# Score products of attention on two row tiles of 64 rows instead of the whole array

**Profiler page.** One profiled execution on the slowest core, in us unless ns is written; L12 is line 12 of the kernel. 1 busy time (PEld: TensorE's weight loads), 2 busy tenths in 40 slices (PEclk: granted clock), 3 DMA queues, 4 the chain that ended last, 5 costly groups with the idle time before them and its releaser, 6 DMA issues.

```text
span 615.0 us, 12999 instructions
## 1 busy us (share of the span) xinstructions
PE 540.7 (88%) x3929; PEld 501.6 (82%) x3929; DVE 409.6 (67%) x1091; ACT 342.6 (56%) x725; POOL 369.3 (60%) x449
## 2 busy tenths in 40 slices
PE   4789999998979879688878899879999999999990
PEld 2679999988979879688867778769999999999980
DVE  2557668896688887968776897434454676766561
ACT  2467777764766656646653544435555555555540
POOL 4546764794876967546537777765555555555330
PEclk9699999996999999979989999989999999999996
DMA  7201221220221032213314334322224765656254
GB/s 213 77 2 61 73 83 53 87 81 24 80 43 47 27 112 59 70 53 78 96 53 95 61 63 48 75 89 75 75 77 139 229 194 185 210 165 194 78 180 163
DMA packets 50017, 59.47 MB, mean 97 GB/s; under 512 B 8723, under 2 KB 43207, under 8 KB 49951
## 3 DMA queue, kind: packets, MB, share of 16 engines
q1 hardware_dynamic: 39840, 39.29, 20.9%
q0 software_dynamic: 9232, 18.77, 11.5%
q10 hardware_dynamic: 879, 0.58, 0.4%
HBM read 36.66 MB, written 22.22 MB: 96 GB/s over the span
## 4 chain that ended last, share of the span: by engine, by line
PE 66%; DVE 13%; issue 9%; DMA 6%; ACT 4%; SPq 2%; POOL 1%; ACTq 0%; DVEq 0%; POOLq 0%
PE pair L839 40%; PE pair L1013 11%; PE pair L885 4%; PE pair L1061 3%; PE pair L912 2%; DMA out<-x1s 2%; PE pair L1072 2%; DVE share L1148 2%; DVE prob L1245 2%; DVE rowmax L1233 1%; PE pair L961 1%; DMA lists<-list_scratch,block_at 1%; DMA wg_sb<-in_L_ffn_Wg 1%; DVE chosen L1111 1%; ACT probT L724 1%
## 5 line engine op out<-in xcount | busy, mean ns | idle before, releaser
L597 POOL DMA_INDIRECT y_scratch<-y_sb,scatter_at x71 | 69.8, 984 | 70.6 <-ACT y_sb L697 63.6
L1013 PE MATMUL pair<-vals,probT 128*128 128x136 f32 x640 | 91.2, 291 | 9.5 <-ACT probT L727 9.4
L1013 PEld LDWEIGHTS pair<-vals,probT 128*128 128x128 f32 x640 | 81.7, 196 | 12.1 <-ACT probT L727 11.9
L583 POOL DMA_INDIRECT xg<-xn_scratch,gather_at x71 | 69.6, 980 | 35.7 <-PE pair L912 26.1
L839 PE MATMUL pair<-w2hi,hThi 128*128 x284 | 85.1, 300 | 2.5 <-ACT y_sb L697 2.5
L1180 DVE TENSOR_TENSOR hTlo<-pair,hThi 128x512 fp32r<-128x512 f32 x71 | 49.1, 691 | 47.1 <-ACT hThi L703 46.9
L839 PE MATMUL pair<-w2hi,hTlo 128*128 x284 | 80.0, 282 | 0.0
L839 PE MATMUL pair<-w2lo,hThi 128*128 x284 | 79.6, 280 | 0.0
L1188 DVE TENSOR_TENSOR hsq<-pair,hrelu 128x512 f32<-128x512 f32 x71 | 49.1, 691 | 44.1 <-ACT hrelu L709 43.2
L656 POOL DMA_INDIRECT list_scratch<-meta,list_at x64 | 66.4, 1038 | 16.5 <-issue 15.0
L709 ACT ACTIVATE hrelu<-pair 128x512 f32<-128x512 f32 x71 | 42.5, 599 | 59.4 <-PE pair L839 59.3
(11 more groups left out here) (167 smaller groups left out, 1518.7 us busy)
## 6 DMA issues: line engine op xcount, KB each, us to landing
raw<-in_L_ffn_W SPq DMA_DIRECT2D x16, 512.0 KB, 4.0
ys<-y_scratch SPq DMA_DIRECT2D x32, 256.0 KB, 2.8
xs<-in_x SPq DMA_DIRECT2D x16, 256.0 KB, 4.7
x_scratch<-xs SPq DMA_DIRECT2D x32, 128.0 KB, 2.0
xn_scratch<-xn SPq DMA_DIRECT2D x32, 128.0 KB, 2.4
x1s<-x_scratch SPq DMA_DIRECT2D x32, 128.0 KB, 2.9
out<-x1s SPq DMA_DIRECT2D x32, 128.0 KB, 2.9
xg<-xn_scratch,gather_at POOLq DMA_INDIRECT x71, 3.1
```

What stands on the lines that cost most here:

```text
L583: pool.indirect_dma_start(xg[i % XG][:, :], None, xn2_dram[0:P * (FULL_AT if i < STARTS[1] else NT), :], bass.IndirectOffsetOnAxis(ap=gath ...
L597: pool.indirect_dma_start(y_dram[:, :], bass.IndirectOffsetOnAxis(ap=scatter_at[:, i:i + 1], axis=0), y_sb[i % YS][:, :], None).then_inc(d ...
L1013: mm = pe.matmul(v_bank[:, 0:UH * VW], probT[u % 2][:, i, :], vals[b % 2][:, c, i, :], start=(i == 0), stop=(i == KC - 1))
```

**Old kernel.**

- median of 3 runs: 616.41 us (609.94 to 622.8)
- the profiled execution: 616.79 us, span 615.0 us, granted clock 0.961
- TensorE matmul busy: 540.7 us (88%)
- VectorE busy: 409.6 us (67%)
- GpSimd busy: 369.3 us (60%)
- ScalarE busy: 342.6 us (56%)
- shares of the chain that ended last: TensorE 66%, VectorE 13%, issue 9%, DMA 6%, ScalarE 4%

**Reference program.**

```python
# x (4, 1024, 256), ctx (4, 77, 256); 16 heads of 16
Q, K, V = heads(layernorm(x) @ Wq + bq), heads(ctx @ Wk + bk), heads(ctx @ Wv + bv)
attn = softmax(einsum('bhqd,bhkd->bhqk', Q, K) / sqrt(16))
x = x + tanh(g_xattn) * (merge(attn @ V) @ Wo + bo)
xt = layernorm(x)                                   # 4096 rows
top_w, top_i = top_k(softmax(xt @ Wg), 2)           # of 8 experts, weights renormalised
h = square(relu(einsum('td,edh->teh', xt, W1)))     # 256 -> 512
out = x + tanh(g_ffn) * einsum('te,ted->td', combine, einsum('teh,ehd->ted', h, W2))
```

**Modification.** Where the columns of the first four heads are made, only rows 0 to 63 of queries and keys are contracted; for the last four heads only rows 64 to 127. The rows left out hold zeros in the keys. The order of the six matmuls changes as well: the two halves alternate, each into its own bank, where before the three passes of one half came first. The number of matmuls, their columns, the operands' types and every wait stay.

```diff
-                    for j in range(2):
-                        js = slice(j * QC, (j + 1) * QC)
-                        mm = three_pass(pair[u % 2][:, j, 0:QC],
-                                        lambda k: qThi[g % 2][:, c, qs], lambda k: qTlo[g % 2][:, c, qs],
-                                        lambda k: khi[b % 2][:, c, js], lambda k: klo[b % 2][:, c, js], 1)
+                    half = [slice(j * P // 2, (j + 1) * P // 2) for j in range(2)]
+                    for i, (q, k) in enumerate(((qThi, khi), (qThi, klo), (qTlo, khi))):
+                        for j in range(2):
+                            mm = pe.matmul(pair[u % 2][:, j, 0:QC], q[g % 2][half[j], c, qs],
+                                           k[b % 2][half[j], c, j * QC:(j + 1) * QC], start=(i == 0), stop=(i == 2))
                     mm.then_inc(t_score, 1)
```

**Outcome.** The edit cost 1.2% of the run time.

The kernel with the change takes 620.89 us (median of 10 runs, 618.67 to 625.52); the kernel before, in 10 runs, took 620.76 us. The ratio to the kernel before is 1.0119, with an interval of 1.007 to 1.0169: not faster, and by the ratio about 1% slower.

What follows compares the result with a forecast made beforehand. TensorE was taken to bound the attention stage. Pairs save 0.31 us a unit; form changes leave about 0.15, or 10 us over 64 units: 616.4 - 10 is about 606 us, between 591 and 618.

Steps and rivals of the forecast that it cites:

- TensorE sets the pace and has the score product on its path: Attention stage, 60 to 300 us: TensorE busy 216.09 of 240 us, ahead of VectorE's 186.48; score product 0.93 of 4.18 us.
- the weight loads would hold a pair to 0.18 us or more: Score matmuls: if loads do not overlap, a pair needs 0.18 us, three pairs 0.54, saving 0.31 us a unit.
- the change of form costs two more of today's extra 0.08 us, 0.16 in all: Into and out of half-array form: two more of the first score matmul's extra 0.08 us (0.22 - 0.142), leaving about 0.15 a unit.
- The forecast's own rival: Score product: halves do not overlap, each form change waits 0.16 us, twice a unit; 20 us, 637 us; chance 0.07 (slower by over 2%).
- most of the net saving reaches the end: Attention units: VectorE's 3.66 us lies under 4.18, the expert stage keeps its length, so most of 10 us reaches the end.

**Why the prediction was wrong.**

The main cause of the outcome: the two half arrays do run side by side and take 0.42 us off TensorE's work in each unit (six steps of 0.142 us became three), but going into the half-array form and out of it, in every unit, costs nearly as much. The little that was left is not seen at the end, where the runs with the change also had a lower granted clock (0.947 against 0.955). Around the score product 0.14 us were added ahead of it, 0.03 at its first pair, 0.10 after its last pair and 0.10 in the work behind it, 0.37 in all. That leaves about 0.05 us a unit. Read directly, from the work ahead to the end of the work behind, the stretch went from 1.76 us to 1.70, and in a unit with two transposes behind it from 1.61 to 1.53: 3 to 5 us over 64 units.

A kernel that only visits the half-array form, with one matmul of 8 columns on 64 rows ahead of each unchanged score product, took 630.23 us; with the same matmul on 128 rows it took 623.72. So the visit alone costs 0.25 us a unit in the trace and 6.5 us at the end. The Trainium skill, TensorEngine Tiling (Array Packing), section Tiling Modes, says that changing the tiling mode drains TensorE; a loss on both sides of the visit agrees with that. What TensorE waits for inside the change, matmuls that are still running or weights that are loaded no longer ahead (behind the last pair the next load starts with its matmul, where it was 0.14 us ahead of it), the runs do not separate.

Of the 15 us between the forecast and the result, 4 are its starting point: 606 was 10 below 616.4, the median of 3 runs, and the 10 runs of the kernel before that stand beside the result have a median of 620.76. The other 10 to 11 are the gain that did not come.

- **That TensorE sets the pace and has the score product on its path: half right.** Time added there arrives in good part. With one more matmul of 8 columns on 128 rows ahead of each score product, 0.11 us a unit or 7 us over 64, the kernel took 623.72 us against 616.03, 7.7 more; on 64 rows, with another 0.25 us a unit or 16 us, it took 6.5 more again, together 14.2 of 23 us. Over 15 units at full clock (the starts of the value products in the trace) a unit was 4.21 us before, 4.27 with 128 rows and 4.51 with 64. Time taken away comes through less: with one pass left out on the whole array, 0.28 us a unit, a unit in the same stretch shrank only from 4.21 to 4.12 us, and the kernel took 612.5 us against 616.18, 3.7 of 18 us and not clear of noise. TensorE waits for ScalarE's copies of the transposed probabilities instead, 9.5 us against 5.5 between 60 and 300 us. With the change a unit there is 4.16 us.
- **That the weight loads would hold a pair to 0.18 us or more: wrong.** Pairs start 0.14 us apart, one step of a single matmul, so the loads of the two halves hide too: both run in the same 0.19 us. That loads overlap could be read from the kernel before, where they start 0.14 us apart and each takes 0.19. This saved 0.42 us a unit where the forecast allowed 0.31.
- **That the change of form costs two more of today's extra 0.08 us, 0.16 in all: wrong, and the step that failed most.** It measured 0.25 us by itself and 0.37 around the pairs. The 0.08 came from a first matmul on the whole array behind other work on the whole array, so no change of form lay in it. With 0.37 in place of 0.16 and 0.42 in place of 0.31, the same sum gives 0.05 us a unit instead of 0.15, 3 us instead of 10; the miss on the loads went the other way and hid part of this one. The forecast's own rival, that the halves do not overlap and each change of form costs 0.16 us twice a unit, had the halves wrong, but its 0.32 us is near the 0.37.
- **That most of the net saving reaches the end: wrong.** VectorE's busy time, 3.66 us a unit, was held against a unit of 4.18 and found below it. But 4.18 is one unit at full clock and with few waits; the 51 units from 60 to 300 us took 4.7 on average. And a busy time below the unit leaves out the waits on the chain through VectorE and ScalarE: with a pass less, only 0.09 of the 0.28 us came off a unit, and the waits for ScalarE's copies grew by 4 us.
- **The clock was not in the sum, and it can account for the rest.** Over 12 runs the change had a mean granted clock of 0.947, the same row tiles with their halves issued in turn 0.947 over 10 runs (620.18 us), and the kernel before 0.955 over the 19 runs beside the latter (616.18 us). Through those 19 runs a straight line has 4.8 us for each 0.01 of clock; 0.009 are 4 us. At a clock of 0.947 the line gives 620.7 us, and the 12 runs of the change average 620.6: at equal clock the two are level, and the 3 to 5 us that TensorE saves are not seen. The line is a correlation from run to run; that the clock alone makes the time is not shown. In the trace the change runs from 224 to 228 us at 0.50 (1.2 GHz) after a wait of 2.37 us, where the kernel before, after a wait of 2.34, stays at 1.00.

What of the clock is shown and what is not: the visits to the half-array form did not lower it (0.956 with 64 rows, 0.952 with 128). The three kernels with pairs had mean clocks of 0.947, 0.947 and, with two units' scores back to back, 0.940; the five without had 0.950 to 0.956, the one with a pass less the lowest of them. So the lower clock went with the pairs, by a gap that is small against the spread of single runs (0.936 to 0.953 with the change). Why was not isolated.

The form explanation was also tried from the other side. With the scores of two units issued back to back, so that one entry and one exit serve twelve matmuls, the row tiles keep 0.51 us per two units against the whole array in the same placement (1.69 against 2.20), 0.26 us a unit where the change keeps 0.05 to 0.08, so the one stay costs 0.34 us of the 0.85 that six steps less would save. The kernel came out below that control, 622.72 against 628.17 us, four runs each with intervals that overlap. The later scores cost more than that (the kernel before took 616.18), so it is no better kernel, only evidence.

**What to carry to other kernels.**

Row tiles halved the streaming time of a product that contracts over 64 rows (three steps of 0.142 us for six), but each stay in that form had a price of 0.25 to 0.37 us for entry and exit, about 2 to 3 steps of 308 columns. Put many such matmuls in one stay, or leave a product of six steps on the whole array. And before a saving on a busy engine is counted as time, look whether the others follow: here some three fifths of added TensorE time reached the end (14.2 of 23 us) and about one fifth of removed time (3.7 of 18 us).

**What the runs showed of the hardware that was not expected.**

- The two row tiles did not wait for each other's place in the order of issue. With the three passes of one half issued before the three of the other, the fourth matmul issued started with the first (both at 102.6 us), and the whole took 0.62 us, as with the halves alternating. The Trainium skill, TensorEngine Tiling (Array Packing), section Tiling Modes, says that tiles operate independently and can load weights and multiply in parallel; the trace agrees. The Trainium skill, TensorE: Matmul & The Clock Gate, Part 3, has matmuls start strictly in program order. Across the two row tiles this trace shows otherwise, and the measurement decides.
- The price of changing the form fell on both sides: 0.15 us ahead of a single small matmul on 64 rows and 0.10 behind it, against the same matmul on 128 rows.
